# Layer 2 after layer 1 of all four chunks, with 4 of its 24 multiply units on GpSimd and 20 on VectorE

## The chip, the cores and the metric

The kernel runs on the eight cores of one Trainium2 chip. Each core computes its own 128 of the 1024 samples, with no exchange between them. The metric is the device time of one execution in microseconds (us), that of the slowest core. A core has the engines TensorE (PE in the profile; its weight loads are PEld), VectorE (DVE), ScalarE (ACT), GpSimd (POOL) and SyncE (SP, which here only issues DMAs). GpSimd does not read the matmul accumulators (PSUM) in this kernel: what it multiplies is first copied to SBUF by ScalarE.

## The reference

Embeddings of 24 tables are gathered, three CIN layers are formed on them, and an MLP follows. In every sample, for every one of 16 embedding columns d:

```python
Xk = X0                                   # (B, 24, 16)
for W in (W0, W1, W2):                    # 64 outputs each
    Wr = W.reshape(24, Xk.shape[1], 64)
    Xk = einsum('bfd,bhd,fho->bod', X0, Xk, Wr)
    outs.append(Xk.sum(axis=2))
h = concatenate([outs, dense_ctx], axis=1)
h = relu(h @ W_top1 + b_top1); h = relu(h @ W_top2 + b_top2); y = h @ W_top3
```

## The kernel before

**Tiling.** A core's 128 samples times 16 columns d are 2048 columns, cut into four chunks of 512, one accumulator bank each. Two chunks are a pair: `c` is the pair, `u` the chunk in it. A bank has rows 0 to 63 for one chunk and 64 to 127 for the other, so the results of both chunks of a pair share one bank.

**Start.** GpSimd gathers 24 features by 24 indirect DMAs (L272). VectorE splits them into three bf16 parts, TensorE transposes these (L342), and ScalarE and VectorE copy the transposed parts to `x0_parts` (L680, L586). Ahead of the transposes TensorE runs `WARM_UP` = 12 matmuls whose result nobody reads (`keep_warm`, L333), from the moment that features 0 to 19 are there.

**Layer 1** is done in steps (u, g): g is one of three groups of products of X0 with itself. For each step TensorE spreads the left factors (`spread_left`, L360) and the partner factors (`spread_partner`, L373) to 96 to 128 rows, ScalarE copies the left ones to `squares` (`copy_left`), VectorE multiplies them by the partners in PSUM (`square`, L596), and TensorE multiplies by the weights (`layer1`, L382) into rows u*64 of bank c of `x1_ps`. `L1_STEPS` has the order: pair 0 takes the three steps of chunk 0 and then those of chunk 1; pair 1 alternates the chunks. The result is copied to `x1_twice`, which holds it twice, in rows 0 to 63 and 64 to 127 (`copy_x1_low`, `copy_x1_high`: seven copies on ScalarE, one on VectorE, L601).

**Layer 2** has 24 units (c, q, u): pair c, one of six tile pairs q, chunk u. TensorE spreads two tiles of X0 to one slot of `spread_ps` (`spread_tiles`, L402; two slots of two banks), and the unit is multiplied by `x1_twice`: by VectorE straight from PSUM (L611) for q = 0 to 3, by GpSimd (L296) for q = 4 and 5 after ScalarE copied the slot to `pool_spread`. So VectorE has 16 units and GpSimd 8. When both chunks of (c, q) are there, `layer2(c, q)` (L419) runs four matmul calls: two tiles `a`, and for each both chunks `u`. An f32 call is two instructions in the trace.

**What sets the order.** Every engine has one queue in program order. The TensorE queue is written out by hand: layer 1 of pair 1 and layer 2 of pair 0 are interleaved there. A spread waits until its slot is free, that is, until VectorE's product or ScalarE's copy of the slot two places back. VectorE and GpSimd write their products to rings of 8 and 4 units in SBUF.

**End.** x2 of each pair is copied (`copy_x2`), transposed (L427), multiplied by the block-diagonal X0 (`interact`, L440 and L441) and summed for layer 3 (`sum_z3`, L452). For pair 0 this lies among layer 2 of pair 1. For pair 1 it comes after all, and then the MLP follows (L546 to L561).

Of the kernel before, what the change touches and what calls it, by code (L numbers as in the profile page):

```python
# [33 lines left out]
P = 128  # L34
# [29 lines left out]
L1_STEPS = (((0, 0), (0, 1), (0, 2), (1, 0), (1, 1), (1, 2)), ((0, 0), (1, 0), (0, 1), (1, 1), (0, 2), (1, 2)))  # L64
# [4 lines left out]
POOL_PAIRS = (4, 5)  # L69
PAIR_ORDER = ((0, 1, 4, 2, 5, 3), (0, 4, 1, 2, 5, 3))  # L70
SPREAD_ORDER = ((0, 4, 0), (0, 0, 0), (0, 0, 1), (0, 4, 1), (0, 1, 0), (0, 1, 1), (0, 5, 0), (0, 5, 1),
# [3 lines left out]
DVE_UNITS = tuple(n for n in SPREAD_ORDER if n[1] not in POOL_PAIRS)  # L75
POOL_UNITS = tuple(n for n in SPREAD_ORDER if n[1] in POOL_PAIRS)
DVE_PAIRS = tuple((c, q) for c in range(PAIRS) for q in PAIR_ORDER[c] if q not in POOL_PAIRS)
RING = 8
POOL_RING = 4
WARM_UP = 12  # L80
# [11 lines left out]
def dlrm_cin_tower(nc, ids, tables, w0, w0_mirror, w1, w2, top1, top1_bias, top2, top2_bias, top3,  # L92
                   dense_t, identity, select_g, select_f, select_h, sum_h, same_sample, out):
    with ExitStack() as ctx:
# [60 lines left out]
        left_banks = [[x2_ps[:, 0], x2_ps[:, 1]], [x2_ps[:, 1]]]  # L155
        partner_banks = [[spread_ps[:, 1, 0], spread_ps[:, 1, 1]], [x1_ps[:, 0]]]
# [19 lines left out]
        gathered = [sem(f"gathered_{i}") for i in range(QUADS)]  # L176
# [8 lines left out]
        x1_made, x1_low, x1_high = sem("x1_made"), sem("x1_low"), sem("x1_high")  # L185
# [3 lines left out]
        tile_spread, spread_copied = sem("tile_spread"), sem("spread_copied")  # L189
# [22 lines left out]
        def l1_step(c, n):  # L212

            u, g = L1_STEPS[c][n]
            return u, g, len(L1_STEPS[0]) * c + n + 1

        def spread_place(c, q, u):

            return SPREAD_ORDER.index((c, q, u))

        def both(tile):

            return tile.rearrange("p u n -> p (u n)")
# [45 lines left out]
        def _(pool):  # L269
            pool.wait_ge(ids_loaded, 16)  # L270
            for f in range(FEATURES):
                nc.gpsimd.indirect_dma_start(  # L272
                    out=embedded[:, f, :], out_offset=None, in_=tables[f],
                    in_offset=bass.IndirectOffsetOnAxis(ap=ids_sb[:, f:f + 1], axis=0),
                ).then_inc(gathered[f // QUAD], 16)
# [13 lines left out]
            def product(c, q, u):  # L289
                n = POOL_UNITS.index((c, q, u))  # L290
                pool.wait_ge(spread_copied, n + 1)
                pool.wait_ge(x1_low, 2 * c + u + 1)
                pool.wait_ge(x1_high, 2 * c + u + 1)
# [6 lines left out]
            def reduce_z1(c):  # L300

                pool.wait_ge(x1_low, 2 * c + 2)
# [13 lines left out]
            product(0, 4, 0)  # L316
            product(0, 4, 1)
# [4 lines left out]
            product(1, 4, 0)  # L322
            product(1, 4, 1)
# [5 lines left out]
        def _(pe):  # L329
# [17 lines left out]
            def spread_left(c, n):  # L347
                u, g, done = l1_step(c, n)
                k = 2 * c + u
                banks = left_banks[c]  # L350
                if n < len(banks):
                    pe.wait_ge(parts_copied[0], 1)
                    pe.wait_ge(parts_copied[1], 1)
                    if c or n:
                        pe.wait_ge(parts_copied[2], 1)
                if c:
                    pe.wait_ge(left_copied, done - 1)
                elif n >= len(banks):
                    pe.wait_ge(left_copied, done - len(banks))
                nc.tensor.matmul(banks[n % len(banks)], select_left[0:X0_ROWS, g, :],  # L360
                                 x0_parts[0:X0_ROWS, k * BANK:(k + 1) * BANK], start=True, stop=True
                                 ).then_inc(left_made, 1)

            def spread_partner(c, n):
                u, g, done = l1_step(c, n)
                k = 2 * c + u
                banks = partner_banks[c]
                if c and n == 0:
                    pe.wait_ge(x1_low, 2)
                    pe.wait_ge(x1_high, 2)  # L370
                elif n >= len(banks):
                    pe.wait_ge(squares_made, done - len(banks))
                nc.tensor.matmul(banks[n % len(banks)], select_partner[0:X0_ROWS, g, :],  # L373
                                 x0_parts[0:X0_ROWS, k * BANK:(k + 1) * BANK], start=True, stop=True
                                 ).then_inc(partner_made, 1)

            def layer1(c, n):

                u, g, done = l1_step(c, n)
                rows = GROUP_ROWS[g]  # L380
                pe.wait_ge(squares_made, done)
                mm = nc.tensor.matmul(x1_ps[u * HIDDEN:(u + 1) * HIDDEN, c, :], w0_sb[0:rows, g, :],  # L382
                                      squares[0:rows, g, (2 * c + u) * BANK:(2 * c + u + 1) * BANK],
                                      start=(g == 0), stop=(g == L1_GROUPS - 1))
                if g == L1_GROUPS - 1:
                    mm.then_inc(x1_made, 1)

            def spread_tiles(c, q, u):

                n = spread_place(c, q, u)  # L390
                if n == 1:
                    pe.wait_ge(squares_made, len(L1_STEPS[0]))
                if n >= 2:
                    before = SPREAD_ORDER[n - 2]
                    if before in DVE_UNITS:
                        pe.wait_ge(products_made, DVE_UNITS.index(before) + 1)
                    else:
                        pe.wait_ge(spread_copied, POOL_UNITS.index(before) + 1)
                k = 2 * c + u
                for a, t in enumerate(TILE_PAIRS[q]):  # L400
                    rows = slice(PAIR_ROWS * (t // 4), PAIR_ROWS * (t // 4 + 1))
                    mm = nc.tensor.matmul(spread_ps[:, n % 2, a, :],  # L402
                                          select_tile[rows, 2 * t:2 * t + 2, :].rearrange("p f h -> p (f h)"),
                                          x0_parts[rows, k * BANK:(k + 1) * BANK], start=True, stop=True,
                                          tile_position=(rows.start, 0))
                mm.then_inc(tile_spread, 1)

            def layer2(c, q):
# [6 lines left out]
                for a, t in enumerate(TILE_PAIRS[q]):  # L415
                    for u in range(2):
                        of_q = (products[:, DVE_UNITS.index((c, q, u)) % RING] if of_dve else
                                pool_products[:, POOL_UNITS.index((c, q, u)) % POOL_RING])
                        mm = nc.tensor.matmul(x2_ps[u * HIDDEN:(u + 1) * HIDDEN, c, :], w1_sb[:, t % 2, t // 2, :], of_q[:, a, :],  # L419
                                              start=(q == order[0] and a == 0), stop=(q == order[-1] and a == 1))  # L420
                mm.then_inc(products_used if of_dve else pool_products_used, 1)
# [36 lines left out]
            pe.wait_ge(gathered[QUADS - 2], 16 * QUAD)  # L458
            keep_warm(WARM_UP)
            transpose_parts()  # L460
            spread_left(0, 0)
            spread_partner(0, 0)
            spread_left(0, 1)
            spread_partner(0, 1)
            pe.wait_ge(w0_ready, 1)
            for n in range(2, len(L1_STEPS[0])):
                spread_left(0, n)
                spread_partner(0, n)
                layer1(0, n - 2)
            spread_tiles(0, 4, 0)  # L470
            layer1(0, 4)
            layer1(0, 5)
            spread_tiles(0, 0, 0)
            spread_tiles(0, 0, 1)
            spread_left(1, 0)
            spread_partner(1, 0)
            spread_tiles(0, 4, 1)
            spread_left(1, 1)
            spread_tiles(0, 1, 0)
            spread_partner(1, 1)  # L480
            spread_left(1, 2)
            pe.wait_ge(w1_loaded, 16 * 2 * NJ)
            layer2(0, 0)
            spread_tiles(0, 1, 1)
            spread_partner(1, 2)
            layer1(1, 0)
            layer1(1, 1)
            spread_left(1, 3)
            spread_tiles(0, 5, 0)
            spread_partner(1, 3)  # L490
            layer2(0, 1)
            spread_tiles(0, 5, 1)
            spread_tiles(0, 2, 0)
            spread_left(1, 4)
            spread_partner(1, 4)
            layer1(1, 2)
            layer1(1, 3)
            layer2(0, 4)
            spread_tiles(0, 2, 1)
            spread_tiles(0, 3, 0)  # L500
            spread_left(1, 5)
            spread_partner(1, 5)
            layer2(0, 2)
            layer1(1, 4)
            layer1(1, 5)
# [366 lines left out]
```

## Time and profile before

| what | value |
|---|---|
| time, median of 3 runs (lowest to highest) | 113.29 us (113.14 to 114.37) |
| the profiled execution's own time | 114.22 us |
| its span on the slowest core (core 1) | 112.4 us |
| span on the other cores | 110.3 to 111.4 us |
| busy: PE / DVE / ACT / POOL | 72.6 / 39.0 / 30.3 / 53.7 us |
| chain that ended last, by engine | PE 58%, POOL 16%, ACT 8%, issue 8%, DVE 5%, DMA 3% |

The busy time of an engine says how much work it had, not that it set the end. The chain of waits goes back from the last instruction to what released each step. The windows view has, for a stretch of time, the busy time of each engine and the granted clock of TensorE, where 1.00 is 2.4 GHz and 0.50 is 1.2 GHz. Times in all views count from the first instruction of the core. The time is longer than the span by 114.22 - 112.4 = 1.8 us, which lie outside the span.

### The profile page before, as it was taken

What the parts mean: (1) busy time and instruction counts of PE and PEld (TensorE: products, weight loads), DVE (VectorE), ACT (ScalarE), POOL (GpSimd) and SP (SyncE); (2) the same over time, 40 slices, a digit from 0 to 9 for tenths busy, and PEclk for the clock granted to TensorE, in tenths of its full rate; (3) what the DMA queues carried; (4) which work ended last, traced back from release to release, by engine and by line L of the source; (5) the groups of instructions that cost most, each with busy time, mean ns of one, the idle gap of its engine ahead of it and who ended that gap; (6) DMA issues with size and microseconds to landing.
All of it is one profiled execution on the core that took longest, in us unless ns stands there. A gap on an engine that the chain in (4) does not pass through costs nothing.

```text
span 112.4 us, 1051 instructions; the slowest of 8 cores (110.3 to 112.4 us)
## 1 busy us (share of the span) xinstructions
PE 72.6 (65%) x376; PEld 27.7 (25%) x376; DVE 39.0 (35%) x77; ACT 30.3 (27%) x58; POOL 53.7 (48%) x47
## 2 busy tenths in 40 slices
PE   0000000000798499999499999796969969977992
PEld 0000000000236421112021222221223423625980
DVE  0007225030402242241981635842564445202021
ACT  4000002010100362128260153239415520044021
POOL 0888778878840090000753069991951796000000
PEclk9999999999999755599855999999999999999999
DMA  2799940000001500000000000000000000000000
GB/s 23 116 267 209 258 111 8 7 6 7 8 6 70 70 0 0 0 0 0 3 0 6 0 0 0 0 0 0 0 0 0 6 3 0 0 0 0 6 3 0
DMA packets 5704, 3.35 MB, mean 30 GB/s; under 512 B 3425, under 2 KB 5234, under 8 KB 5698
## 3 DMA queue, kind: packets, MB, share of 16 engines
q1 hardware_dynamic: 4928, 3.08, 12.8%
q0 software_dynamic: 768, 0.20, 1.7%
q8 instruction: 3, 0.05, 0.2%
q14 instruction: 3, 0.02, 0.1%
q10 hardware_dynamic: 2, 0.00, 0.0%
HBM read 3.08 MB, written 0.20 MB: 29 GB/s over the span
## 4 chain that ended last, share of the span: by engine, by line
PE 58%; POOL 16%; ACT 8%; issue 8%; DVE 5%; DMA 3%; DVEq 0%
PE x_ps L419 20%; POOL embedded L272 16%; PE x_ps L382 8%; PE spread_ps L402 5%; PE x_ps L333 5%; PE x_ps L360 4%; DVE products L611 4%; ACT x_twice L680 3%; PE x_ps L342 3%; PE x_ps L452 3%; PE spread_ps L373 2%; ACT pool_spread L680 2%; DMA embedded<-in_tbl,ids_sb 2%; PE x_ps L373 2%; DMA ids_sb<-in_ids 2%
## 5 line engine op out<-in xcount | busy, mean ns | idle before, releaser
L296 POOL TENSOR_TENSOR pool_products<-pool_spread,x_twice 128x1024 f32<-128x1024 f32 x8 | 18.8, 2361 | 25.5 <-ACT pool_spread L680 14.2
L272 POOL DMA_INDIRECT embedded<-in_tbl,ids_sb x24 | 23.3, 970 | 8.5 <-issue 6.2
L611 DVE TENSOR_TENSOR products<-spread_ps,x_twice 128x1024 f32<-128x1024 f32 x16 | 19.4, 1223 | 21.1 <-PE spread_ps L402 21.0
L333 PE MATMUL x_ps<-select_tile,ident_bf 128*128 128x512 bf16 x12 | 5.3, 630 | 28.9 <-DMA embedded<-in_tbl,ids_sb 28.9
L419 PE MATMUL x_ps<-products,w_sb 128*64 128x512 f32 x64 | 17.4, 662 | 2.8 <-DVE products L611 2.8
L382 PE MATMUL x_ps<-squares,w_sb 112*64 112x512 f32 (+2 forms) x24 | 11.6, 704 | 0.0
L680 ACT ACTIVATE squares<-x_ps 112x512 f32<-112x512 f32 (+2 forms) x12 | 7.1, 595 | 15.8 <-PE x_ps L360 15.7
L333 PEld LDWEIGHTS x_ps<-select_tile,ident_bf 128*128 128x128 bf16 x12 | 1.6, 143 | 31.7 <-issue 31.7
L680 ACT ACTIVATE pool_spread<-spread_ps 128x1024 f32<-128x1024 f32 x8 | 8.1, 1021 | 4.5 <-PE spread_ps L402 4.4
L402 PE MATMUL spread_ps<-x_parts,select_tile 32*128 32x512 bf16 x48 | 8.4, 400 | 0.8 <-ACT pool_spread L680 0.8
L285 POOL TENSOR_TENSOR block_x<-grouped_x,mask 128x1536 f32<-128x1536 f32 x2 | 5.7, 2834 | 6.6 <-DMA grouped_x<-x_groups 6.6
L680 ACT ACTIVATE embedded_df<-embedded 128x64 f32<-128x64 f32 x6 | 2.2, 360 | 20.7 <-DMA embedded<-in_tbl,ids_sb 20.7
L419 PE MATMUL x_ps<-pool_products,w_sb 128*64 128x512 f32 x32 | 7.7, 602 | 0.0
L419 PEld LDWEIGHTS x_ps<-products,w_sb 128*64 128x64 f32 x64 | 4.6, 146 | 10.5 <-issue 6.0
L360 PE MATMUL x_ps<-x_parts,select_left 96*128 96x512 bf16 x12 | 6.3, 521 | 1.4 <-ACT x_parts L680 1.4
L575 DVE CAST embedded_parts<-embedded 128x64 bf16<-128x64 f32 x6 | 1.3, 211 | 16.6 <-DMA embedded<-in_tbl,ids_sb 16.6
L596 DVE TENSOR_TENSOR squares<-squares,spread_ps 112x512 f32<-112x512 f32 (+2 forms) x6 | 4.1, 687 | 7.7 <-ACT squares L680 7.7
L680 ACT ACTIVATE x_twice<-x_ps 64x512 f32<-64x512 f32 x7 | 4.1, 590 | 3.1 <-PE x_ps L382 3.0
L596 DVE TENSOR_TENSOR squares<-squares,x_ps 112x512 f32<-112x512 f32 (+2 forms) x6 | 4.1, 682 | 0.7 <-PE x_ps L373 0.6
L402 PEld LDWEIGHTS spread_ps<-x_parts,select_tile 32*128 32x128 bf16 x48 | 1.7, 92 | 10.7 <-issue 7.3
L680 ACT ACTIVATE z<-x_ps 64x32 f32<-64x32 f32 (+2 forms) x5 | 1.0, 200 | 11.7 <-PE x_ps L452 8.3
L373 PE MATMUL x_ps<-x_parts,select_partner 96*128 96x512 bf16 x6 | 2.7, 455 | 1.7 <-DVE x_twice L601 1.7
(75 smaller groups left out, 75.5 us busy)
## 6 DMA issues: line engine op xcount, KB each, us to landing
top_sb<-in_top SPq DMA_DIRECT2D x1, 512.0 KB
w_sb<-in_w SPq DMA_DIRECT2D x5, 96.0 KB
select_f_sb<-in_select_f SPq DMA_DIRECT2D x1, 448.0 KB
embedded<-in_tbl,ids_sb POOLq DMA_INDIRECT x24
w_sb<-in_w SPq DMA_DIRECT2D x1, 384.0 KB
top_z<-in_top SPq DMA_DIRECT2D x1, 256.0 KB
select_g_sb<-in_select_g SPq DMA_DIRECT2D x1, 192.0 KB
x_groups<-embedded_df SPq DMA_DIRECT2D x1, 192.0 KB
```

What stands on the lines that cost most here:

```text
L272: nc.gpsimd.indirect_dma_start(out=embedded[:, f, :], out_offset=None, in_=tables[f], in_offset=bass.IndirectOffsetOnAxis(ap=ids_sb[:, f:f ...
L285: nc.gpsimd.tensor_tensor(block_x0[:, g, 1:, :], grouped_x0[:, g, :].unsqueeze(3).broadcast_to(shape), mask[:].unsqueeze(1).unsqueeze(1).b ...
L296: nc.gpsimd.tensor_tensor(pool_products[:, n % POOL_RING], pool_spread[:, n], x1_twice[:, c, u].unsqueeze(1).broadcast_to([P, 2, BANK]), A ...
L333: nc.tensor.matmul(x1_ps[:, 0], ident_bf16[:], select_tile[:].rearrange("p f h -> p (f h)")[:, 0:BANK], start=True, stop=True)
L360: nc.tensor.matmul(banks[n % len(banks)], select_left[0:X0_ROWS, g, :], x0_parts[0:X0_ROWS, k * BANK:(k + 1) * BANK], start=True, stop=Tru ...
L373: nc.tensor.matmul(banks[n % len(banks)], select_partner[0:X0_ROWS, g, :], x0_parts[0:X0_ROWS, k * BANK:(k + 1) * BANK], start=True, stop=True
L382: mm = nc.tensor.matmul(x1_ps[u * HIDDEN:(u + 1) * HIDDEN, c, :], w0_sb[0:rows, g, :], squares[0:rows, g, (2 * c + u) * BANK:(2 * c + u + ...
L402: mm = nc.tensor.matmul(spread_ps[:, n % 2, a, :], select_tile[rows, 2 * t:2 * t + 2, :].rearrange("p f h -> p (f h)"), x0_parts[rows, k * ...
L419: mm = nc.tensor.matmul(x2_ps[u * HIDDEN:(u + 1) * HIDDEN, c, :], w1_sb[:, t % 2, t // 2, :], of_q[:, a, :], start=(q == order[0] and a == ...
L596: nc.vector.tensor_tensor(at, at, banks[n % len(banks)][rows], ALU.mult).then_inc(squares_made, 1)
L611: nc.vector.tensor_tensor(products[:, n % RING], spread_ps[:, spread_place(c, q, u) % 2], x1_twice[:, c, u].unsqueeze(1).broadcast_to([P, ...
L680: return nc.scalar.activation(dst, src, ACT.Copy)
```

## The change

- Layer 1 works on both chunks of a pair at once: `spread_partners`, `square` and `layer1` take (c, g) and handle u = 0 and 1. `layer1(c, g)` issues its two calls, to rows 0 to 63 and 64 to 127, one behind the other in both pairs. VectorE has 6 squares of 1024 columns where it had 12 of 512. The partner factors always go to `spread_ps`, the left ones to two banks of `x2_ps`.
- All of layer 1 stands ahead of layer 2 in TensorE's queue, apart from the first two spreads of layer 2.
- Only q = 5 is GpSimd's. Its units are spread to the two banks of `x1_ps`, which hold both pairs' x1 until `x1_twice` is full. So VectorE has 20 units and GpSimd 4, and ScalarE has 4 slot copies for 8.
- The copies of x1: chunk 0 of a pair on ScalarE, chunk 1 on VectorE, 4 each.
- `layer2` takes one tile `a` (a half: two calls, one per chunk), and a spread stands between the halves.
- `WARM_UP` is 20 for 12, and starts when features 0 to 17 are there. The gathers have 12 semaphores for 6.

```diff
-POOL_PAIRS = (4, 5)
-PAIR_ORDER = ((0, 1, 4, 2, 5, 3), (0, 4, 1, 2, 5, 3))
+POOL_PAIRS = (5,)
+PAIR_ORDER = ((0, 1, 2, 3, 5, 4), (0, 1, 5, 2, 3, 4))
-WARM_UP = 12
+WARM_UP = 20
@@ tensor
+            def spread_lefts(c, g):
+                for u in range(2):
+                    n = left_step(c, g, u)
+                    if n >= 2:
+                        pe.wait_ge(left_copied, n - 1)
+                    nc.tensor.matmul(left_banks[n % 2], ...).then_inc(left_made, 1)
+            def spread_partners(c, g):
+                n = l1_step(c, g)
+                if n >= 2:
+                    pe.wait_ge(squares_made, n - 1)
+                for u in range(2):
+                    mm = nc.tensor.matmul(spread_ps[:, n % 2, u, :], ...)
+                mm.then_inc(partner_made, 1)
+            def layer1(c, g):
+                pe.wait_ge(squares_made, l1_step(c, g) + 1)
+                for u in range(2):
+                    mm = nc.tensor.matmul(x1_ps[u * HIDDEN:(u + 1) * HIDDEN, c, :], ...)
+            def spread_for_dve(c, q, u):
+                n = DVE_UNITS.index((c, q, u))
+                if n >= 2:
+                    pe.wait_ge(products_made, n - 1)
+                else:
+                    pe.wait_ge(squares_made, 2 * L1_GROUPS - 1 + n)
+            def spread_for_pool(n):
+                if n:
+                    pe.wait_ge(spread_copied, n)
+                else:
+                    pe.wait_ge(x1_twice_ready[1][0], 2)
+                    pe.wait_ge(x1_twice_ready[1][1], 2)
+            def layer2(c, q, a):
+                if of_dve:
+                    pe.wait_ge(products_made, DVE_UNITS.index((c, q, 1)) + 1)
...
+            layer1(0, 2)
+            spread_partners(1, 1)
+            spread_lefts(1, 2)
+            layer1(1, 0)
+            spread_partners(1, 2)
+            layer1(1, 1)
+            spread_for_dve(0, 0, 0)
+            spread_for_dve(0, 0, 1)
+            layer1(1, 2)
+            layer2(0, 0, 0)
+            spread_for_dve(0, 1, 0)
+            layer2(0, 0, 1)
+            spread_for_dve(0, 1, 1)
+            spread_for_pool(0)
+            layer2(0, 1, 0)
+            spread_for_dve(0, 2, 0)
+            spread_for_pool(1)
+            layer2(0, 1, 1)
+            spread_for_dve(0, 2, 1)
+            layer2(0, 2, 0)
+            spread_for_dve(0, 3, 0)
+            spread_for_pool(2)
+            layer2(0, 2, 1)
+            spread_for_dve(0, 3, 1)
+            spread_for_pool(3)
+            layer2(0, 3, 0)
+            spread_for_dve(0, 4, 0)
+            layer2(0, 3, 1)
+            spread_for_dve(0, 4, 1)
+            layer2(0, 5, 0)
+            layer2(0, 5, 1)
+            spread_for_dve(1, 0, 0)
+            layer2(0, 4, 0)
+            spread_for_dve(1, 0, 1)
...
@@ vector
+            for g in range(L1_GROUPS):
+                square(0, g)
+            square(1, 0)
+            copy_x1(0, 1)
+            square(1, 1)
+            square(1, 2)
             product(0, 0, 0)
             product(0, 0, 1)
             product(0, 1, 0)
+            copy_x1(1, 1)
             product(0, 1, 1)
+            for n in DVE_UNITS[4:]:
+                product(*n)
@@ scalar
+            copy_left(1, 1, 1)
+            copy_x1(0, 0)
+            copy_left(1, 2, 0)
+            copy_left(1, 2, 1)
+            copy_x1(1, 0)
+            for n in range(len(POOL_UNITS)):
+                copy_spread(n)
             copy_x2(0)
```

The rest of TensorE's new queue, from `spread_for_dve(1, 0, 1)` on, goes on in the same way: a half of layer 2, a spread one or two units ahead, a half. The two transposes and the two interactions of pair 0 stand among it, `layer2(1, 5)` between them, and behind the last spread come `sum_z3(0)`, `layer2(1, 3)` and `layer2(1, 4)`.

## Rows read from the trace of the kernel before

**Rows 1.** Cores view: span and mean granted clock.

```profile
core 1: 112.4 us, clock 0.924
core 2: 110.3 us, clock 0.938
```

**Rows 2.** Windows, core 1: busy us (count) PE, PEld, DVE, ACT, POOL; clock; DMA.

```profile
38.00:40.00 2.00, 0.83 (x3) 0.29 (x4) 0.75 (x2) 1.26 (x3) 0.92 (x1) 0.52 0.18 21
...
48.00:49.00 1.00, 1.00 (x3) 0.07 (x2) 0.57 (x1) 0.00 (x0) 0.00 (x0) 0.84 0.00 0
...
54.00:55.00 1.00, 0.00 (x0) 0.00 (x0) 0.97 (x2) 0.26 (x1) 1.00 (x1) 1.00 0.03 8
55.00:56.00 1.00, 0.76 (x3) 0.21 (x3) 0.87 (x2) 0.00 (x0) 0.53 (x1) 0.57 0.00 0
...
61.00:62.00 1.00, 1.00 (x4) 0.00 (x0) 0.00 (x0) 0.00 (x0) 0.00 (x0) 0.51 0.00 0
...
66.00:70.00 4.00, 4.00 (x22) 1.00 (x18) 1.91 (x2) 1.50 (x2) 4.00 (x2) 1.00 0.00 0
```

**Rows 3.** The same view of core 2.

```profile
42.00:44.00 2.00, 2.00 (x4) 0.20 (x3) 0.68 (x1) 0.07 (x1) 1.03 (x1) 0.57 0.00 0
...
52.00:54.00 2.00, 0.91 (x4) 0.28 (x4) 1.83 (x3) 0.27 (x2) 1.38 (x1) 0.99 0.01 4
```

**Rows 4.** Chain of waits, core 1, layer 1: start us, us, what.

```profile
39.17 0.61 PE x_ps L360
...
41.91 1.90 PE x_ps L382 x2
...
49.32 0.22 PE spread_ps L373
49.54 1.00 PE x_ps L382 x2
...
62.80 1.01 PE x_ps L382 x4
```

**Rows 5.** Chain of waits, core 1, layer 2 and what follows.

```profile
84.29 0.59 PE x_ps L427 x4
...
87.28 0.17 PE x_ps L440 x2
...
87.99 0.54 PE spread_ps L402 x4
...
91.10 0.34 PE spread_ps L402 x2
91.46 1.24 DVE products L611
...
92.74 1.94 PE x_ps L419 x8
94.68 0.32 PE spread_ps L402 x2
95.00 1.87 PE x_ps L419 x8
96.87 1.22 PE x_ps L452 x21
...
100.02 0.61 ACT x L680
```

**Rows 6.** Groups by line and form, core 1: busy us, mean ns, idle before.

```profile
L272 POOL DMA_INDIRECT embedded<-in_tbl,ids_sb x24 | 23.3, 970 | 8.5 <-issue 6.2 <-DMA ids_sb<-in_ids 2.3
L611 DVE TENSOR_TENSOR products<-spread_ps,x_twice 128x1024 f32<-128x1024 f32 x16 | 19.4, 1223 | 21.1 <-PE spread_ps L402 21.0
L296 POOL TENSOR_TENSOR pool_products<-pool_spread,x_twice 128x1024 f32<-128x1024 f32 x8 | 18.8, 2361 | 25.5 <-ACT pool_spread L680 14.2 <-ACT x_twice L680 11.3
...
L680 ACT ACTIVATE x_twice<-x_ps 64x512 f32<-64x512 f32 x7 | 4.1, 590 | 3.1 <-PE x_ps L382 3.0
...
L601 DVE COPY x_twice<-x_ps 64x512 f32<-64x512 f32 x1 | 0.7, 696 | 0.0
```

More of the change, by code:

```diff
@@ L175, in dlrm_cin_tower @@
         top_loaded = sem("top_loaded")
-        gathered = [sem(f"gathered_{i}") for i in range(QUADS)]
+        gathered = [sem(f"gathered_{i}") for i in range(FEATURES // 2)]
         pads_cleared = sem("pads_cleared")
@@ L184, in dlrm_cin_tower @@
         w0_ready = sem("w0_ready")
-        x1_made, x1_low, x1_high = sem("x1_made"), sem("x1_low"), sem("x1_high")
+        x1_made = sem("x1_made")
+        x1_twice_ready = [[sem(f"x1_twice_{c}{u}") for u in range(2)] for c in range(PAIRS)]
         z1_reduced = sem("z1_reduced")
@@ L210, in dlrm_cin_tower, with left_step, l1_step, slot_of @@
         )
[L212 to L223, printed above, removed]
+        def left_step(c, g, u):
+            return 2 * (L1_GROUPS * c + g) + u
+        def l1_step(c, g):
+            return L1_GROUPS * c + g
+        def slot_of(c, q, u):
+            return spread_ps[:, DVE_UNITS.index((c, q, u)) % 2]
         def inter_places(n):
@@ L345, in transpose_parts @@
                         mm.then_inc(parts_transposed, 1)
[L347 to L375, printed above, removed]
@@ L377, in layer1 @@
-            def layer1(c, n):
-                u, g, done = l1_step(c, n)
-                rows = GROUP_ROWS[g]
[L381 to L384, printed above, removed]
+            def spread_lefts(c, g):
+                for u in range(2):
+                    n = left_step(c, g, u)
+                    k = 2 * c + u
+                    if n >= 2:
+                        pe.wait_ge(left_copied, n - 1)
+                    nc.tensor.matmul(left_banks[n % 2], select_left[0:X0_ROWS, g, :],
+                                     x0_parts[0:X0_ROWS, k * BANK:(k + 1) * BANK], start=True, stop=True
+                                     ).then_inc(left_made, 1)
@@ new lines, in spread_partners @@
+            def spread_partners(c, g):
[3 more added lines that the diff above has]
+                for u in range(2):
+                    k = 2 * c + u
+                    mm = nc.tensor.matmul(spread_ps[:, n % 2, u, :], select_partner[0:X0_ROWS, g, :],
+                                          x0_parts[0:X0_ROWS, k * BANK:(k + 1) * BANK], start=True, stop=True)
+                mm.then_inc(partner_made, 1)
+            def layer1(c, g):
+                rows = GROUP_ROWS[g]
+                pe.wait_ge(squares_made, l1_step(c, g) + 1)
+                for u in range(2):
+                    mm = nc.tensor.matmul(x1_ps[u * HIDDEN:(u + 1) * HIDDEN, c, :], w0_sb[0:rows, g, :],
+                                          squares[0:rows, g, (2 * c + u) * BANK:(2 * c + u + 1) * BANK],
+                                          start=(g == 0), stop=(g == L1_GROUPS - 1))
@@ L414, in layer2 @@
                     pe.wait_ge(pool_products_made, POOL_UNITS.index((c, q, 1)) + 1)
[L415 to L421, printed above, removed]
+                t = TILE_PAIRS[q][a]
+                for u in range(2):
+                    of_q = (products[:, DVE_UNITS.index((c, q, u)) % RING] if of_dve else
+                            pool_products[:, POOL_UNITS.index((c, q, u)) % POOL_RING])
+                    mm = nc.tensor.matmul(x2_ps[u * HIDDEN:(u + 1) * HIDDEN, c, :], w1_sb[:, t % 2, t // 2, :], of_q[:, a, :],
+                                          start=(q == order[0] and a == 0), stop=(q == order[-1] and a == 1))
+                if a == 1:
+                    mm.then_inc(products_used if of_dve else pool_products_used, 1)
             def transpose_groups(c, half):
@@ L457, in _ @@
             pe.wait_ge(select_ready, 1)
-            pe.wait_ge(gathered[QUADS - 2], 16 * QUAD)
+            pe.wait_ge(gathered[2 * QUADS - 4], 32)
             keep_warm(WARM_UP)
             transpose_parts()
[L461 to L464, printed above, removed]
-            pe.wait_ge(w0_ready, 1)
[L466 to L469, printed above, removed]
@@ L486, in _ @@
[L486 to L502, printed above, removed]
@@ L503, in _ @@
-            layer2(0, 2)
-            layer1(1, 4)
-            layer1(1, 5)
-            spread_tiles(0, 3, 1)
-            spread_tiles(1, 4, 0)
-            layer2(0, 5)
-            spread_tiles(1, 4, 1)
-            spread_tiles(1, 0, 0)
-            layer2(0, 3)
-            spread_tiles(1, 0, 1)
-            spread_tiles(1, 1, 0)
-            layer2(1, 0)
+            for copied in parts_copied[0:2]:
+                pe.wait_ge(copied, 1)
+            spread_partners(0, 0)
+            pe.wait_ge(parts_copied[2], 1)
@@ new lines, in _ @@
+            spread_lefts(0, 0)
+            spread_lefts(0, 1)
+            spread_partners(0, 1)
+            pe.wait_ge(w0_ready, 1)
+            spread_lefts(0, 2)
+            layer1(0, 0)
+            spread_partners(0, 2)
+            spread_lefts(1, 0)
+            layer1(0, 1)
+            spread_partners(1, 0)
+            spread_lefts(1, 1)
+            layer1(0, 2)
[3 more added lines that the diff above has]
+            spread_partners(1, 2)
@@ new lines, in _ @@
+            layer2(0, 2, 0)
[13 more added lines that the diff above has]
+            spread_for_dve(1, 0, 1)
+            layer2(0, 4, 1)
@@ L515, in _ @@
+            spread_for_dve(1, 1, 0)
+            layer2(1, 0, 0)
+            spread_for_dve(1, 1, 1)
+            layer2(1, 0, 1)
+            pe.wait_ge(spread_copied, len(POOL_UNITS))
             transpose_groups(0, 0)
             transpose_groups(0, 1)
-            spread_tiles(1, 1, 1)
-            spread_tiles(1, 5, 0)
-            layer2(1, 4)
+            spread_for_dve(1, 2, 0)
+            layer2(1, 1, 0)
+            spread_for_dve(1, 2, 1)
+            layer2(1, 1, 1)
             pe.wait_ge(block_ready, 2)
```

189 lines of the change are left out of this document (62 added, 127 removed), and 3 rows, old and new, of the table SPREAD_ORDER.

## The prediction

> **What bounds the kernel now.** I read the cores view first [rows 1]: core 1 ends last, at 112.4 us, and core 2 at 110.3, so 2 us hang on something that differs between cores. The windows view shows what: the granted clock. A mean between 0.50 and 1.00 in a window places the change of level in it. On core 1 it fell to the 1.2 GHz level at 38.1 us (0.52 in 38 to 40) and rose at 48.3 (0.84 in 48 to 49), fell again at 55.1, right behind a microsecond with no PE work at all, and rose at 62.0 [rows 2]. On core 2 the first rise came at 43.7 [rows 3]. Then I followed the chain of waits. From the first spread of layer 1 at 39.17 [rows 4] to the copy of x2 at 100.02 [rows 5] it is nearly all PE: 60.8 us. Ahead of it are the gathers and transposes, behind it a tail of 112.4 - 100.0 = 12.4 us. The change leaves both as they are, so the sum is about these 60.8 us.
>
> **Prices, from rows.** A lone layer-1 call takes 1.90 us at the low clock and 1.00 at the high one; two calls to the two halves of a bank, one behind the other, take 1.01 together (x4 instructions) [rows 4]. So they run at the same time. A bf16 spread behind another takes 0.22 (low 0.43, twice that). A tile spread behind matmuls takes 0.32, two of them 0.54; a product starts 0.36 behind the start of its spread and takes 1.24, and the matmul that waited for it starts 0.04 later; a whole `layer2` takes 1.87 [rows 5]. ScalarE copies 512 columns in 0.59; a VectorE copy of x1 takes 0.70, a GpSimd product 2.36 [rows 6]. The trace has no 1024-column square. Its lower bound is one present square, its upper bound two of them. I take the product's 1.22 [rows 6], the same operation, size and sources.
>
> **A half of layer 2.** The trace has no `layer2` of two calls alone. Below it is 1.87 / 2 = 0.94 [rows 5]; above, the same count of instructions in layer 1, 1.01 [rows 4]. I take 1.01: four instructions of two overlapping calls, then a change to another kind of matmul. Nine of the twelve `layer2` are cut in this way, which costs 9 x 0.15 = 1.4 us, and a spread alone costs 0.32 where a spread in a row of two costs 0.27 [rows 5]. This speaks against the change, and so does a rule of the Trainium skill: TensorEngine Tiling (Array Packing), section Tiling Modes, says that a change of tiling mode drains TensorE. Here spreads of 32 rows and matmuls of 64 columns alternate, and the rows agree: 0.32 behind a change against 0.22 without. By the rule both the cut and the lone spread must cost; by the plain half of 1.87 the kernel would be 1.4 us faster than my sum.
>
> **Layer 1, step by step on core 1.** PE starts at 39.17, as now, at the low clock. The warm-up I cost at nothing: it lies in the wait for the last gathers. It has 8 matmuls more and starts two gathers earlier, 2 x (23.3 + 6.2) / 24 = 2.5 us [rows 6]. All 8 at the low rate of 0.43 are 3.4 us, so without cover it would cost at most 0.9; but the clock stood at 1.00 ahead of 38.1 [rows 2], so part of them run in 0.22. The partners (0,0) and the lefts (0,0) end at 40.9. ScalarE's two copies, each behind its spread's 0.61 [rows 4] and 0.04, end at 41.9, the square at 43.2. PE meanwhile gives out the next spreads as ScalarE frees their banks, until 44.1. The first `layer1` runs 44.1 to 46.0, then four spreads to 47.8, then the second, in which I let the clock rise at 48.3 as now, to 49.1; two partners and two lefts to 50.0; `layer1(0, 2)` to T = 51.0. At the high clock a group is 1.01 + 0.98 = 2.0 us of PE, against 1.22 of VectorE and 1.2 of ScalarE, so PE is the bound. Pair 0 alone saves three calls: 6 x 1.00 becomes 3 x 1.01 at the high clock.
>
> From T, VectorE copies chunk 1 of x1 (2 x 0.70), and only then makes squares (1,1) and (1,2), until T + 4.0; ScalarE's copies of x1 delay the last lefts by 1.2 beside it. PE waits 0.4 for square (1,1) and ends layer 1 at T + 5.3. The two products (0,0) end at T + 6.6 = 57.6: 1.3 us of idle PE.
>
> **Layer 2 of pair 0 is a serial loop.** `layer2(0, q, 0)` waits for both products of q, and the spreads of q + 1 stand behind it. From the end of one pair of products to the next: 0.04 + 1.01 + 0.32 + 1.01 + 0.36 + 1.24 = 4.0 us, plus 0.22 where a GpSimd spread lies between, 4.2. PE has 2.7 to 2.9 of work in it and idles 1.3. There are four such steps. In the first, VectorE also copies x1 of pair 1 between two products: spread done, product (0,1,0) to 2.6, copies to 4.0, product to 5.3. So 57.6 + 5.3 + 4.2 + 4.2 = 71.3, and the fourth runs into the next part. The unit pair q = 4 that moves from GpSimd to VectorE is one of the four steps; it costs 1.3 us there.
>
> **The rest is PE-bound.** From 71.3, products are ahead: 12 halves (12.1), three whole `layer2` (5.6), 12 lone spreads (3.8), transposes 0.59, two interactions at 87.99 - 87.28 = 0.71, `sum_z3(0)` 1.22 [rows 5]: 24.8 us. VectorE has 12 products in it, 15 us, hidden. GpSimd's last product ends near 79, before it is wanted; it now has 4 x 2.36 for 8 x 2.36. Layer 2 ends at 96.1, with the tail 108.5, that is 3.9 less than 112.4.
>
> **The clock in it.** The present trace fell to the low level after 1.2 us or more without PE work [rows 2]; on core 2 the fall is at 54.0, behind 1.1 idle of 2 us [rows 3]. It did not fall later. The new kernel has a gap of 1.3 us near 56, then, in the first serial step, 1.3 and 0.9 us of idle between 60.3 and 62.9. That is as thin a stretch as the one that fell, so I expect a fall on the slowest core. What a low stretch costs: in a serial step only the PE part doubles, 2.7 us more for a step wholly at 1.2 GHz. The present one lasted 6.9 us (55.1 to 62.0) [rows 2]. Bounds: nothing, and 2.5 for a stretch of about 7 us; I take 1.2, half of it, since matmuls that fill the array follow at once. Sum: 108.5 + 1.2 = 109.7, a gain of 2.7.
>
> **Against the times.** The profiled execution took 114.22; by the sum it becomes 111.5. The median of the runs shown is 0.93 below that execution, so the same gain gives 113.29 - 2.7 = 110.6.
>
> **Rivals.**
> - *No second low stretch* (chance 0.22): the gaps are broken by matmuls on the full array, which held the clock from 62 on. 113.29 - 3.9 = 109.4. With a half at 0.94 it would be 108.0.
> - *A long second stretch* (0.22): 2.5 instead of 1.2, or a first rise one step later on the slowest core (spreads instead of layer-1 calls fill 41 to 44): 111.9, with both near 113.
> - *The cover that the interleaving gave is worth more than the pairing* (0.16), the case on the other side: the low clock holds through the serial part. Each of the last three steps then takes 6.7 instead of 4.2, which is 7.5 us for the 3.9 won: 116.9. It decides from about 1.5 such steps on (3.9 / 2.5), a low stretch in layer 2 of some 9 us. For it: PE would have a third of each step idle. Against it: in the trace, every fall was followed by a rise once calls in pairs ran, as by L419 before 62.
> - *The change moves nothing* (0.05): pairing (3.0) and the present second low stretch (half of 6.9, 3.4) are won, the cuts (1.4) and four serial steps (4 x 1.3) given back: 6.4 against 6.6, so 113.3. Against it: the present kernel has such waits too, as the product at 91.46 for which PE waits [rows 5].
>
> The forecast has 0.35. The range that leaves out 2 in 10: 107.9 (no low stretch and cheap halves) to 114.6 (part of the slower case). The forecast's own range is 109.4 to 111.9. About 1% is what a measurement of this kernel can tell from no change, so faster means under 112.2 (the forecast, the first rival, and half to two thirds of the second): 0.68. Within 1%: 0.17. Slower: 0.15.
>
> **What the new profile would show.** Layer-1 calls as x4 in 1.01 in both pairs, and x1 of pair 0 made near 51; if the first `layer1` is before 43 or after 45, the opening step is wrong. VectorE idle of 1.4 us ahead of each first product of a pair, released by L402's successor, and PE idle of 1.2 ahead of each first half in pair 0, released by VectorE products: four times. PE dense from about 74 to 96 with halves at 1.01. Clock at 0.50 once between 56 and 70. The prediction fails if the low level comes back more than once in layer 2 or never lets go, if squares of 1024 columns cost far over 1.22, or if the second part waits for products.

## The result, and the profile after

The changed kernel takes 118.85 us (median of 4 runs, 118.19 to 119.38), the kernel before 113.83 us in the same comparison (113.14 to 114.60). The ratio is 1.043, with an interval of 1.027 to 1.060: it is slower by 4.3%. Forecast were 110.6 us, a gain.

The profiled execution took 119.36 us. Its cores, in the cores view of the changed kernel (span, mean granted clock), where [rows 1] stood:

```profile
core 3: 117.5 us, clock 0.855
...
core 5: 112.4 us, clock 0.909
```

The slowest core was 5.1 us behind the fastest, and the spans follow the clocks on all eight cores: the lower the clock, the longer the span, to within 0.3 us. The page has the clock in 40 slices, in tenths of full speed:

```profile
PEclk9999999999996555599998555555699999999999
```

There are again two low stretches, but the second is longer than the first. The windows view of core 3 places both (busy us and count of PE, PEld, DVE, ACT, POOL; then clock, DMA share and GB/s), as in [rows 2]:

```profile
48.00:50.00 2.00, 2.00 (x6) 0.38 (x6) 0.55 (x1) 0.77 (x2) 0.00 (x0) 0.50 0.00 0
50.00:52.00 2.00, 2.00 (x9) 0.51 (x10) 1.22 (x1) 1.08 (x2) 0.00 (x0) 0.99 0.00 0
...
58.00:60.00 2.00, 1.29 (x6) 0.32 (x6) 0.57 (x1) 0.62 (x2) 0.00 (x0) 1.00 0.00 0
60.00:62.00 2.00, 1.44 (x8) 0.29 (x6) 1.82 (x2) 0.00 (x0) 0.00 (x0) 1.00 0.00 0
62.00:64.00 2.00, 0.39 (x2) 0.12 (x2) 1.94 (x3) 0.60 (x1) 0.00 (x0) 0.92 0.03 8
64.00:70.00 6.00, 5.38 (x14) 0.82 (x14) 1.74 (x3) 1.45 (x2) 4.12 (x2) 0.50 0.00 0
70.00:76.00 6.00, 5.15 (x15) 0.85 (x16) 2.02 (x2) 1.02 (x1) 5.76 (x6) 0.50 0.00 0
76.00:82.00 6.00, 5.11 (x16) 0.79 (x12) 2.45 (x2) 1.02 (x1) 6.00 (x4) 0.50 0.00 0
...
84.00:86.00 2.00, 2.00 (x12) 0.43 (x8) 0.43 (x1) 0.00 (x0) 0.00 (x0) 0.96 0.00 0
```

The first stretch ends at 50.0. The second begins at 63.7, behind windows in which PE was busy for 1.3, 1.4 and 0.4 of 2 us, and ends only at 84.2: 20.5 us, where the kernel before had 6.9. In it PE is busy for 5.1 to 5.4 of every 6 us (64 to 82), and the clock still does not rise. It rises behind a stretch with no waits at all, from 77.55 on. Core 3 is no exception: in the same execution the long stretch lasted 20.5 us on five other cores and 17.1 on core 4. On core 5, the fastest, the clock was low for 13.6 us in layer 2.

The chain of waits of core 3 through the serial part (start us, us, what), which answers to [rows 4, 5]:

```profile
57.35 1.23 DVE products L606
...
58.71 1.08 PE x_ps L407 x4
59.79 0.34 PE spread_ps L372 x2
...
62.86 1.24 DVE products L606
...
64.14 1.97 PE x_ps L407 x4
66.11 0.54 PE spread_ps L372 x2
66.65 0.43 PE x_ps L372 x2
67.08 1.91 PE x_ps L407 x4
68.98 0.56 PE spread_ps L372 x2
69.57 1.24 DVE products L606
...
70.85 1.97 PE x_ps L407 x4
...
85.53 1.01 PE x_ps L407 x4
86.54 0.32 PE spread_ps L372 x2
...
105.43 0.61 ACT x L667
```

Here L606 is the product, L407 `layer2` and L372 the spread. From 64.10 to 70.80 one serial step can be read off: half, spread for VectorE, spread for GpSimd, half, spread, product. It takes 6.70 us, and the five PE terms in it (1.97, 0.54, 0.43, 1.91, 0.56) are about twice what they cost later (1.01, 0.32). Layer 2 ends at 105.43.

Two groups of core 3, against [rows 6] (busy us, mean ns of one, idle before and what ended it):

```profile
L606 DVE TENSOR_TENSOR products<-spread_ps,x_twice 128x1024 f32<-128x1024 f32 x20 | 24.4, 1225 | 20.0 <-PE spread_ps L372 19.4
...
L289 POOL TENSOR_TENSOR pool_products<-pool_spread,x_twice 128x1024 f32<-128x1024 f32 x4 | 9.3, 2340 | 23.7 <-ACT pool_spread L667 23.7
```

VectorE's product costs what it did (L611 before), and VectorE idled 19.4 us for spreads. The amount of its work was not the limit, though every serial step waits for one of its products.

### The profile page after: what moved, and what is told of

The parts are those of the page before. It is cut to its first block, busy times and chain, and to the rows that moved or that the text cites. A ratio compares the mean times of both kernels' runs of the same rounds, so it can differ in the third digit from the quotient of the medians.

```text
span 117.5 us, 1049 instructions; the slowest of 8 cores (112.4 to 117.5 us)
## 1 busy us (share of the span) xinstructions
PE 77.2 (66%) x384; PEld 28.1 (24%) x384; DVE 45.7 (39%) x78; ACT 24.7 (21%) x51; POOL 44.4 (38%) x43
## 4 chain that ended last, share of the span: by engine, by line
PE 60%; POOL 14%; issue 10%; DVE 7%; DMA 3%; ACT 3%; DVEq 0%
PE x_ps L407 24%; POOL embedded L266 14%; PE spread_ps L372 6%; PE x_ps L362 5%; PE x_ps L323 5%; DVE products L606 4%; PE x_ps L343 3%; PE spread_ps L353 3%; PE x_ps L332 3%; PE x_ps L441 3%; DMA embedded<-in_tbl,ids_sb 2%; DVE x_twice L597 2%; DMA ids_sb<-in_ids 1%; DVE squares L591 1%; ACT x_parts L667 1%
## 5 line engine op out<-in xcount | busy, mean ns | idle before, releaser
L606 DVE TENSOR_TENSOR products<-spread_ps,x_twice 128x1024 f32<-128x1024 f32 x20 | 24.4, 1225 | 20.0 <-PE spread_ps L372 19.4
L407 PE MATMUL x_ps<-products,w_sb 128*64 128x512 f32 x80 | 26.5, 754 | 4.3 <-DVE products L606 4.3
L289 POOL TENSOR_TENSOR pool_products<-pool_spread,x_twice 128x1024 f32<-128x1024 f32 x4 | 9.3, 2340 | 23.7 <-ACT pool_spread L667 23.7
L591 DVE TENSOR_TENSOR squares<-squares,spread_ps 112x1024 f32<-112x1024 f32 (+2 forms) x6 | 7.2, 1219 | 7.9 <-PE spread_ps L353 5.0
L372 PE MATMUL spread_ps<-x_parts,select_tile 32*128 32x512 bf16 x40 | 8.9, 449 | 0.0
L407 PEld LDWEIGHTS x_ps<-products,w_sb 128*64 128x64 f32 x80 | 5.8, 156 | 12.0 <-DVE products L606 5.9
L362 PE MATMUL x_ps<-squares,w_sb 112*64 112x512 f32 (+2 forms) x24 | 8.3, 774 | 0.3 <-DVE squares L591 0.3
L667 ACT ACTIVATE pool_spread<-x_ps 128x1024 f32<-128x1024 f32 x4 | 4.1, 1024 | 15.0 <-PE x_ps L372 15.0
L372 PEld LDWEIGHTS spread_ps<-x_parts,select_tile 32*128 32x128 bf16 x40 | 1.9, 93 | 19.6 <-issue 13.9
L353 PE MATMUL spread_ps<-x_parts,select_partner 96*128 96x512 bf16 x12 | 5.0, 507 | 1.4 <-ACT x_parts L667 1.4
L407 PE MATMUL x_ps<-pool_products,w_sb 128*64 128x512 f32 x16 | 4.9, 708 | 0.0
L332 PE MATMUL x_ps<-ident_bf,embedded_parts 128*96 128x128 bf16 x16 | 3.1, 365 | 2.4 <-issue 2.4
L372 PE MATMUL x_ps<-x_parts,select_tile 32*128 32x512 bf16 x8 | 3.5, 556 | 1.5 <-DVE x_twice L597 1.5
```

Source lines behind the costliest of these rows:

```text
L289: nc.gpsimd.tensor_tensor(pool_products[:, n % POOL_RING], pool_spread[:, n], x1_twice[:, c, u].unsqueeze(1).broadcast_to([P, 2, BANK]), A ...
L332: mm = nc.tensor.transpose(parts_banks[0:X0_ROWS, bank, n * P:(n + 1) * P], embedded_parts[:, :, :, d].rearrange("p j r -> p (j r)"), iden ...
L353: mm = nc.tensor.matmul(spread_ps[:, n % 2, u, :], select_partner[0:X0_ROWS, g, :], x0_parts[0:X0_ROWS, k * BANK:(k + 1) * BANK], start=Tr ...
L372: mm = nc.tensor.matmul(to[:, a, :], select_tile[rows, 2 * t:2 * t + 2, :].rearrange("p f h -> p (f h)"), x0_parts[rows, k * BANK:(k + 1) ...
L591: nc.vector.tensor_tensor(at, at, spread_ps[rows, n % 2].rearrange("p u n -> p (u n)"), ALU.mult).then_inc(squares_made, 1)
L606: nc.vector.tensor_tensor(products[:, n % RING], slot_of(c, q, u), x1_twice[:, c, u].unsqueeze(1).broadcast_to([P, 2, BANK]), ALU.mult).th ...
```

## The experiments

Every run below was timed against the kernel before on its own chip, so ratios are compared and not times alone.

**Fill the waits.** The two theories were the clock (TensorE's waits let it fall, and it then doubles the serial steps) and VectorE (its extra units and the serial waits themselves). The first run leaves the order alone and gives TensorE something to do while it waits:

```diff
+            def fill(n):
+                for _ in range(n):
+                    nc.tensor.matmul(x2_ps[:, 1], ident_bf16[:], select_tile[...][:, 0:BANK], start=True, stop=True)
...
+            fill(5)
             pe.wait_ge(w1_loaded, 16 * 2 * NJ)
             layer2(0, 0, 0)
...
+            fill(6)
             spread_for_pool(0)
+            fill(3)
             layer2(0, 1, 0)
...
+            fill(5)
             layer2(0, 2, 0)
...
+            fill(4)
             layer2(0, 3, 0)
```

> The changed kernel with 23 idle matmuls (bf16, 512 columns, into a bank that is free then) put into TensorE's waits of the serial part: 5 ahead of layer2(0,0,0), 6 ahead of the first GpSimd spread, 3, 5 and 4 ahead of layer2(0,1,0), (0,2,0) and (0,3,0). Nothing else moves, so the serial steps and VectorE's 20 units stay. Theory 1 (the low clock is kept by TensorE's waits, and doubles its part of each serial step): the clock stays at 2.4 GHz from about 50 us on, a serial step goes from 6.7 back to about 4.2 us, and the time falls from 118.9 to about 111.5. Rival (VectorE's extra units and the serial waits themselves cost the time, the clock only goes along): the extra matmuls change nothing or cost up to 23 x 0.22 = 5 us, 119 to 124.

Measured: 111.88 us, ratio 0.978 (0.975 to 0.981). 23 matmuls whose result nobody reads took about 7 us off the changed kernel. The clock theory had said 111.5, the rival 119 to 124. On all eight cores of the profiled execution the granted clock was 1.00 from 54 to 92 us. So the second low stretch is what made the change slower, and the serial waits alone did not.

**Only the first gaps.** The same without the last two fills.

> The changed kernel with idle matmuls only in the opening gaps of layer 2 (5 ahead of layer2(0,0,0), 6 ahead of the first GpSimd spread, 3 ahead of layer2(0,1,0)), none in the two later serial steps, which wait 1.3 and 0.9 us each. If the low clock is started by the opening gaps and only kept by its own slowness, the serial steps at the high clock (2.9 us of work in 4.2) hold it: 111.5 to 112.5, as with all the gaps filled. Rival (a serial step with a third of it idle lets the clock fall by itself): 114 to 118.5, with a low stretch that begins behind 65 us.

Measured: 111.90 us, ratio 0.980 (0.975 to 0.985), the same as with all of them. The chain of core 2 shows the serial steps without any fill in them (L329 is the fill ahead of them, L413 `layer2`, L378 the spreads, L615 the product):

```profile
63.74 0.75 PE x_ps L329 x3
...
64.52 1.08 PE x_ps L413 x4
65.59 0.32 PE spread_ps L378 x2
65.92 0.22 PE x_ps L378 x2
66.13 1.01 PE x_ps L413 x4
67.14 0.34 PE spread_ps L378 x2
...
67.50 1.24 DVE products L615
...
68.78 1.08 PE x_ps L413 x4
```

From 64.52 to 68.78 a step takes 4.26 us, PE waits 1.3 of it, and the clock stays at 2.4 GHz. On all eight cores it was 1.00 from 54 to 90 us. So serial steps need not bring the clock down. What the fills removed is the fall in the opening of layer 2: there PE waits for the first products (1.3 us on core 3), then for VectorE's copies of x1 (1.5 and 0.8 us, with one short spread between the two). The three waits were filled together, so which of them is enough is not shown.

It is not a rule that a serial step keeps the clock with which it is entered. Core 5 of the changed kernel, in the same execution as core 3 above, shows both changes inside the steps:

```profile
62.00:64.00 2.00, 2.00 (x8) 0.42 (x8) 0.83 (x1) 0.41 (x1) 1.96 (x1) 0.50 0.00 0
64.00:66.00 2.00, 1.77 (x6) 0.09 (x2) 0.58 (x2) 0.61 (x1) 1.31 (x1) 0.67 0.00 0
66.00:68.00 2.00, 0.90 (x4) 0.20 (x4) 1.04 (x1) 0.00 (x0) 2.00 (x2) 1.00 0.00 0
68.00:70.00 2.00, 2.00 (x10) 0.34 (x8) 1.23 (x1) 1.02 (x1) 1.76 (x5) 0.69 0.00 0
```

The clock fell at 61.9 and rose at 65.3, when PE had worked without a wait since 61.24. It fell again at 68.8, behind one wait of 1.3 us of the kind that every serial step has, and stayed low until 79.0. Why this core lost the clock there, and eight cores with the opening filled did not, stays open.

Of this the Trainium skill says, in TensorE: Matmul & The Clock Gate, section Loop structure matters more than you think, that the order of the loop decides whether the matmuls keep the high clock. The next run agrees: it changes only the order of one queue, and the clock was 1.00 from 54 to 92 us on all eight cores.

**Issue the spreads one unit earlier.** The mend that needs no filler: each spread stands ahead of the half that waits.

```diff
-            layer2(0, 0, 0)
             spread_for_dve(0, 1, 0)
-            layer2(0, 0, 1)
+            layer2(0, 0, 0)
             spread_for_dve(0, 1, 1)
+            layer2(0, 0, 1)
+            spread_for_dve(0, 2, 0)
             spread_for_pool(0)
             layer2(0, 1, 0)
...
```

> The changed kernel with every spread for VectorE in pair 0 issued one unit earlier, ahead of the half of layer 2 that waits for products, so that VectorE does not wait for it. Same work, same split of the units (20 and 4). Theory 1: a step falls from 6.7 us to about 2.9, TensorE has no gap over 1 us after the first step, the clock stays high or falls once for a short time; layer 2 ends near 93 to 95 and the time is 107 to 109.5. Rival (VectorE with 20 units is the limit): 20 x 1.23 plus two x1 copies is 26 us at least, which still lets layer 2 end near 93, so if steps stay at 4 us or more with TensorE idle and VectorE busy, the rival holds and the time is above 113.

Measured: 107.39 us, ratio 0.939 (0.934 to 0.944). It has the changed kernel's work and its split of the units, only the order of one queue differs, and it beats both kernels. Its chain on core 2, behind the first step:

```profile
64.93 1.01 PE x_ps L407 x4
65.94 0.32 PE spread_ps L372 x2
66.26 1.01 PE x_ps L407 x4
67.27 0.32 PE spread_ps L372 x2
67.59 0.21 PE x_ps L372 x2
67.81 1.01 PE x_ps L407 x4
```

No product is on the path: two halves, two spreads and a GpSimd spread make 2.88 us, where the serial step had 4.26 and 6.70. The copy of x2 starts at 93.6. The step from 1.043 to 0.980 is thus what the low stretch cost, and the step from 0.980 to 0.939 is what the serial waits cost with the clock high: some 4.5 us, near the 4 x 1.3 that the prediction gave for them.

**GpSimd's share.** The same order with q = 4 and 5 on GpSimd, as before the change.

```diff
-POOL_PAIRS = (5,)
+POOL_PAIRS = (5, 4)
...
             product(0, 5, 0)
             product(0, 5, 1)
-            reduce_z1(0)
-            block_diagonal(1)
+            product(0, 4, 0)
+            product(0, 4, 1)
             product(1, 5, 0)
             product(1, 5, 1)
+            product(1, 4, 0)
+            product(1, 4, 1)
+            block_diagonal(1)
+            reduce_z1(0)
             reduce_z1(1)
...
```

> a_ahead (spreads one unit ahead) with the split of the kernel before: q = 4 and 5 on GpSimd, 8 units, and 16 on VectorE. layer2(0,4), (1,5) and (1,4) stand where GpSimd has them ready, and its products come ahead of its other work. Theory (TensorE sets the time, VectorE's share is hidden): 106.5 to 108.5, the same as a_ahead's 107.4. Rival (VectorE's 20 units cost time): 4 x 1.23 = 4.9 us less on VectorE, 102.5 to 105.

Measured: 106.16 us, ratio 0.931 (0.927 to 0.935), 0.3 us below the range of the first theory and above that of the rival. The two ratios are 0.8% apart and their intervals just overlap (0.934 to 0.935), so moving four units to GpSimd is worth about 1%, and by the far ends of the intervals at most 1.8%. What that 1% is was not settled: in TensorE's queue `layer2` of the GpSimd pairs and the transposes of pair 0 also stand elsewhere in this run (not shown above).

**The warm-up of the change, undone.**

```diff
-WARM_UP = 20
+WARM_UP = 12
...
+            pe.wait_ge(gathered[2 * QUADS - 3], 32)
```

> The changed kernel with the warm-up of the kernel before: 12 matmuls, started when features 0 to 19 are there. Theory: the longer and earlier warm-up does nothing, since the clock falls among the transposes in both: 118 to 119.5. Rival (the earlier warm-up leaves a longer gap ahead of the transposes, 2.4 us for 0.5, and so a later first rise): 1 to 2 us less, 116.5 to 118.

Measured: 118.46 us, ratio 1.038 (1.030 to 1.045), against 1.043 (1.027 to 1.060) with 20. The longer warm-up that started earlier changed nothing, as costed.

**A warm-up that reaches layer 1.** 28 matmuls for 20, and 4 more behind the transposes, where TensorE waits for the copies to `x0_parts`:

```diff
-WARM_UP = 20
+WARM_UP = 28
...
             transpose_parts()
+            keep_warm(4)
```

> a_ahead with 28 warm-up matmuls for 20, so that they reach to the transposes, and 4 more between the transposes and layer 1, where TensorE waits 1.4 us for copies. Theory (gaps around the transposes let the clock fall): the first low stretch, some 38 to 48 us, gets shorter by a third or more, 104 to 106.5. Rival (the transposes themselves do not hold the clock): unchanged stretch, 107 to 108.

Measured, on top of the spreads issued earlier: 104.09 us, ratio 0.909 (0.902 to 0.915). The profiled execution was the longest of the four, at 105.99 us. Its cores view:

```profile
core 3: 99.9 us, clock 1.000
...
core 5: 104.1 us, clock 0.951
core 6: 102.0 us, clock 0.983
...
```

On six cores the clock never fell. Core 5 still had the first stretch, 10.2 us from 38.3 on, and ended some 4 us later. A low stretch on one core of eight sets the time. The two parts of the warm-up, taken together, make it rarer without ruling it out.

The same on the changed kernel, serial order included:

> The changed kernel as it is, serial order included, with 28 + 4 warm-up matmuls. Layer 1 then runs at 2.4 GHz and ends some 4 us earlier. Theory (the clock is lost in the opening gaps of layer 2, however it was before them): the low stretch in the serial part stays, and only layer 1's share is won: 114 to 116.5. Rival (a clock that never fell in layer 1 also survives the opening gaps): 107 to 109.

Measured: 116.91 us (115.38 to 118.10), with the kernel before at 114.25. The median is 0.4 us above what the theory said (114 to 116.5) and far from the rival (107 to 109), but the profile holds the better answer, since its eight cores fell out differently. The cores view, and then a window of core 5 and one of core 6:

```profile
core 5: 104.5 us, clock 1.000
core 6: 113.5 us, clock 0.910
```

```profile
66.00:68.00 2.00, 0.89 (x6) 0.29 (x6) 1.23 (x1) 1.02 (x1) 1.84 (x4) 1.00 0.00 0
```

```profile
60.00:62.00 2.00, 1.99 (x8) 0.33 (x8) 0.17 (x1) 0.29 (x1) 1.63 (x1) 0.70 0.00 0
```

The same program on the same chip: on core 5 the opening gaps passed without a fall, the serial steps too (the first window, with PE busy for 0.89 of 2 us at 1.00), and the whole changed kernel took 104.5 us; on core 6 the clock fell at 60.8 (the second window) and it took 113.5. Both left layer 1 at the high clock. The others lie between: the clock was low for 3.4 us on cores 0 and 3, for 10.2 on cores 4 and 7, for 17.1 on cores 1 and 2. The expectation that a core always loses the clock in the opening was thus wrong for core 5. For the slowest of eight cores it held.

**The kernel before.** Three parts of it were tried alone. Fill in its one gap, here into the bank `x1_ps[:, 1]`:

```diff
             spread_left(1, 0)
+            fill(7)
             spread_partner(1, 0)
```

> The kernel before with 7 idle matmuls in its one gap of 1.7 us near 54 us, behind spread_left(1, 0), in a bank that is free then. Theory 1 (a gap among light work is what lets the clock fall): the second low stretch, 55.1 to 62.0, is gone or shorter, and the time falls from 113.5 by 2 to 3.4 us, to 110 to 111.5. Rival (the clock falls by its own course, or by the kind of work, whatever fills the gap): the stretch stays and the time is 113 to 114.

Measured: 113.01 us, ratio 0.990 (0.986 to 0.994): 1.2 us less than the 114.21 of the kernel before on that chip, where 2 to 3.4 were expected. The time alone would also fit the rival. The profile does not: on seven of eight cores the second low stretch is gone (clock 1.00 from 50 to 92 us), where the kernel before had one on every core. On the slowest core, core 2, the clock still fell, for 3.4 us where it had been 6.9:

```profile
56.00:58.00 2.00, 1.74 (x6) 0.40 (x7) 2.00 (x3) 1.49 (x3) 1.52 (x1) 0.85 0.00 0
58.00:60.00 2.00, 2.00 (x8) 0.49 (x4) 0.18 (x1) 0.00 (x0) 0.84 (x1) 0.50 0.03 8
60.00:62.00 2.00, 2.00 (x10) 0.39 (x7) 0.78 (x1) 0.00 (x0) 0.00 (x0) 0.79 0.00 0
```

So the gap was the cause on most cores, but filling it did not save all eight, and the slowest sets the time. Pairing the two calls of layer 1 in pair 0:

```diff
-L1_STEPS = (((0, 0), (0, 1), (0, 2), (1, 0), (1, 1), (1, 2)), ...
+L1_STEPS = (((0, 0), (1, 0), (0, 1), (1, 1), (0, 2), (1, 2)), ...
...
-            for n in range(2, len(L1_STEPS[0])):
-                spread_left(0, n)
-                spread_partner(0, n)
+            for n in range(2, len(L1_STEPS[0]), 2):
+                for m in (n, n + 1):
+                    spread_left(0, m)
+                    spread_partner(0, m)
                 layer1(0, n - 2)
+                layer1(0, n - 1)
```

> The kernel before with one part of the change alone: in pair 0 of layer 1 the two calls for the two chunks stand next to each other, as in pair 1. Theory 1: three pairs of 1.0 us where six calls of 1.0 (high clock) or 1.9 (low) stood: 3 to 4 us less in layer 1, of which some is given back because ScalarE and VectorE feed it; 109.5 to 111.5. Rival (layer 1 of pair 0 is bound by its chain of copies and squares, not by TensorE): under 1 us gained, 112.5 to 113.5.

Measured: 113.13 us, ratio 0.990 (0.987 to 0.993): in the rival's range. Windows of core 1 show where the rest went:

```profile
50.00:52.00 2.00, 1.24 (x7) 0.21 (x5) 0.25 (x1) 1.53 (x3) 0.20 (x1) 1.00 0.00 0
52.00:54.00 2.00, 0.15 (x1) 0.10 (x1) 1.83 (x3) 0.84 (x2) 2.00 (x1) 0.86 0.01 4
54.00:56.00 2.00, 2.00 (x7) 0.33 (x6) 1.66 (x2) 0.98 (x2) 0.14 (x1) 0.50 0.00 0
```

TensorE has 1.39 us of work in the 4 us from 50 on and waits for the copies of x1. What it saved turned into a longer wait, and behind that wait the clock fell. In this run every core has a second stretch of 6.8 us, where four cores of the kernel before had one of 3.4. And the warm-up:

```diff
-WARM_UP = 12
+WARM_UP = 16
...
             transpose_parts()
+            keep_warm(4)
```

> The kernel before with 16 + 4 warm-up matmuls, nothing else. If its first low stretch (38.1 to 48.3 us) goes as it did in the other order: 109.5 to 111.5. Rival (its light, unpaired layer 1 lets the clock fall anyway): 112.5 to 113.5.

Measured: 110.89 us, ratio 0.973 (0.966 to 0.980). That is in the theory's range: the first low stretch is gone on all eight cores, and the slowest (109.3 us) ran at 1.00 until 53.1. Eight more matmuls are worth more to the kernel before than pairing or filling.

**The best version**: spreads one unit ahead, 8 units on GpSimd, 28 + 4 warm-up matmuls.

> The two gains together: spreads one unit ahead with GpSimd's 8 units (106.2) and 28 + 4 warm-up matmuls (which took 3.3 us off a_ahead). If they add up: 102.5 to 104. Rival (with the clock high in layer 1, VectorE and GpSimd bound it, and the split costs): 104 or more.

Measured: 103.25 us (102.93 to 103.52), ratio 0.907 (0.900 to 0.914). The two gains add up as expected (102.5 to 104). Beside 0.909 for the version with 4 units on GpSimd, the split does not show any more.

## Why the prediction was wrong

**The step that failed** is "What a low stretch costs", in the part on the clock in layer 2. The fall itself was forecast, with its place: the thin stretch from 60.3 to 62.9, measured 61.4 to 64.1, and the clock fell at 63.7. Its price was mis-sized. I took 1.2 us, with 2.5 as the upper bound, from a stretch of 6.9 us in the kernel before, and argued that a rise follows at once because matmuls that fill the array do. Measured was a stretch of 20.5 us that cost 8.1 to 8.3. On core 3 (the first row has points in time, the others durations in us):

| stretch | forecast | measured | late by |
|---|---|---|---|
| to the second product (0,0,1) | 57.6 | 58.58 | 1.0 |
| first serial step | 5.3 | 5.52 | 0.2 |
| second | 4.2 | 6.70 | 2.5 |
| third | 4.2 | 6.71 (to 77.51) | 2.5 |
| rest of layer 2 | 24.8 | 27.92 (77.51 to 105.43) | 3.1 |

That is 9.3 us: 8.1 to 8.3 in the second low stretch, and 1.0 from the first, which ended at 50.0 where I had kept 48.3. The sum of 108.5 plus 9.3 is 117.8, against a span of 117.5.

**What held.** A serial step at the high clock: 4.2 forecast, 4.26 measured. A half of layer 2: 1.01, and the lone spread 0.32, as read from their nearest rows. The first `layer1` of the changed kernel began at 44.35, forecast 44.1. A 1024-column square took 1.23. GpSimd's products and VectorE's 20 units were hidden outside the serial steps. Core 5 of the changed kernel with the longer warm-up, where the clock never fell, shows layer 2 as the sum has it: 5.52 us for the first serial step (5.3 forecast), 4.27 for each of the other two (4.2), and 24.86 for the rest (24.8). The sum without the second stretch, 109.4 on the median, stands beside 111.9 with the fills in; there the slowest core of the first such run had its first rise at 51.6 where I had kept 48.3.

**The rival that came true** was the one on the other side, with a chance of 0.16: the low clock holds through the serial part, each of the last steps takes 6.7. It took 6.70 and 6.71. Its 116.9 was 2 us short, for the later first rise and because the low clock held on into the part behind the steps. The argument against it ("every fall was followed by a rise once calls in pairs ran") misread the trace: the first rise of core 1, at 48.3, came among lone layer-1 calls. What both rises share is that PE had worked without a wait of note before them, from 39.17 and from 55.24 on. A low stretch with a wait in every round was not in that trace.

**What was missing from the range.** It took the slower case in only in part, to 114.6. The time is that of the slowest of eight cores: for a fall that some cores escape, the chance that none has it is small, and the run with 104.5 and 113.5 us on two cores shows how far they part.

## What to carry to other kernels

Where TensorE runs f32 or bf16 matmuls between waits, read the granted clock of every core before pricing any edit: here its level was worth more than any of the work that was moved. In a queue written by hand, issue what the next product needs ahead of the matmul that waits for this one; a loop that waits once per round kept the low clock on seven of eight cores here until its waits ended. And where a wait can't be removed, a few matmuls into a free bank are cheap insurance: 14 and 23 of them gave the same time here.

## What the runs showed of the hardware that I had not expected

- One loop, two speeds: the serial step ran at 4.26 us or at 6.70 us, depending on the clock. On core 3 PE was busy for 5.1 to 5.4 of every 6 us at 1.2 GHz (64 to 82), and the clock did not come back until it had worked without a wait from 77.55 to 84.2. At 2.4 GHz the same steps, with PE busy for two thirds of the time, kept the clock on eight cores of one run and lost it on core 5 of another.
- The transposes alone do not cost the clock. With the waits ahead of them and behind them filled, six of eight cores ran at 1.000 throughout; without, in the same order of spreads, all eight fell between 36 and 39 us.
- Two cores of one chip, in one execution of one program with equal work: 104.5 and 113.5 us.
